# Latent attention: rotating the context inside the attention block instead of in a stage ahead of it

### Which function is being tuned?

```python
def _L1_xattn_ref(hidden_q, kv_c, Wq, w_kc_q, w_kc_kv, W_qr, W_kr, Wo):
    # hidden_q (2, 256, 512), kv_c (2, 4096, 128); 16 heads, K = 128, D_C = 128, D_CQ = 384, R = 64
    q_hk = (hidden_q @ Wq.T).reshape(Bv, Sv, H, K)
    q_big = jnp.einsum('bshk,hkq->bshq', q_hk, w_kc_q)
    q_big = _apply_rope(q_big, sin_q[None, :, None, :], cos_q[None, :, None, :])
    kv_r = _apply_rope(kv_c, sin_k[None], cos_k[None])    # x * cos + rotate_half(x) * sin
    q_r = jnp.einsum('bshq,hqr->bhsr', q_big, W_qr)
    k_r = jnp.einsum('bld,hdr->bhlr', kv_r, W_kr)
    scores = jnp.einsum('bhsr,bhlr->bhsl', q_r, k_r)
    attn = jax.nn.softmax(scores, axis=-1)
    ctx_c = jnp.einsum('bhsl,bld->bhsd', attn, kv_r)
    ctx_lat = jnp.einsum('bhsd,hkd->bhsk', ctx_c, w_kc_kv)
    return ctx_lat.transpose(0, 2, 1, 3).reshape(Bv, Sv, H * K) @ Wo.T
```

### What was edited?

The context block goes. Its work moves into the attention block, in the same rounds of 512 keys. The raw context, the tables and the intermediate rows no longer have two buffers each: they are loaded for all rounds into the memory that `kvT_hi`, `kvT_lo` and `kv_hl` will hold, and each round is overwritten in place. The 8 rounds of batch 0 stand between the pieces of group 0's query side and between the peeks, which now go through the keys chunk by chunk and use two banks instead of four. The 8 rounds of batch 1 stand one in each of the groups 0 to 7: products and sum in steps 9 and 10 of the group ahead (the first one in steps 1 and 2 of group 0), the split in steps 11 and 13, the transposes and copies in steps 7 and 8, through `Gb`. The residue of the split moves from VectorE to GpSimd. The context's columns are reordered on the host (even ones first), and the two weights that meet them likewise.

```diff
     with ExitStack() as outer:
         mo = Mem(nc, outer, "la")
+
+        with ExitStack() as inputs:
+            mi = Mem(nc, inputs, "in")
+            raw_all, table_all = (mi.sb(n, [P, BATCH * KEYS]) for n in ("raw_all", "table_all"))
+            rows_all = mi.sb("rows_all", [P, kv_tiles, 2 * DL])
         kvT_hi, kvT_lo = (mo.sb(n, [P, BATCH * KEYS], F32R) for n in ("kvT_hi", "kvT_lo"))
         kv_hl = mo.sb("kv_hl", [P, kv_tiles, 2 * DL], F32R)
-
...
+
+            def turned_in(G, s):
+
+                if G == 0 and s in (1, 2):
+                    return EARLY, s - 1
+                if G + EARLY + 1 < ROUNDS and s in (TURN, TURN + 1):
+                    return EARLY + G + 1, s - TURN
+                return None, None
...
-                sp.dma_start(cosq[:, :, :], dram["cos_q"].rearrange("(c p) s -> p c s", p=P)).then_inc(tables, 16)
-                sp.dma_start(sinq[:, :, :], dram["sin_q"].rearrange("(c p) s -> p c s", p=P)).then_inc(tables, 16)
...
                 load_wq(0)
+                load_rows(0, loaded[0])
                 load_wkc(0)
+                load_rows(1, loaded[1])
+                sp.dma_start(cosq[:, :, :], dram["cos_q"].rearrange("(c p) s -> p c s", p=P)).then_inc(tables, 16)
+                sp.dma_start(sinq[:, :, :], dram["sin_q"].rearrange("(c p) s -> p c s", p=P)).then_inc(tables, 16)
+                for n in range(2, EARLY):
+                    load_rows(n, loaded[n])
                 load_wkv(0)
...
-                sp.wait_ge(S["qhk_ps"], 2)
+                for n in range(EARLY, ROUNDS):
+                    load_rows(n, rest_loaded)
+                sp.wait_ge(S["qhk_ps"], 2)
+                load_wq(2)
...
+                def across(n, k, dst):
+
+                    for t in range(RT):
+                        last = nc.tensor.transpose(dst[:, t * P:(t + 1) * P],
+                                                   rows_of(n, k)[:, t, :].bitcast(F32), g.ident[:, :])
+                    last.then_inc(S["tp_ps"], 1)
+
+                def early_rows(n):
+                    pe.wait_ge(S["klo_ready"], n + 1)
+                    if n >= 2:
+                        pe.wait_ge(S["tp_copied"], 2 * (n - 1))
+                    for k in range(2):
+                        across(n, k, g.bank[2 * k + n % 2])
+
+                def first_peeks(c):
+                    pe.wait_ge(S["tp_copied"], 2 * EARLY if c == EARLY - 1 else 2 * c + 1)
+                    for t in range(QT):
+                        n = c * QT + t
+                        if n >= 2:
+                            pe.wait_ge(S["max_done"], n - 1)
+                        peek(0, n, g.bank[t] if c == EARLY - 1 else MX[n % 2])
...
-                    t, c = n // (KEYS // CH), n % (KEYS // CH)
+                    t, c = n % QT, n // QT
...
-                pe.wait_ge(tables, 32)
                 project(0, 0)
                 project(0, 1)
                 widen(0, range(QC))
+                early_rows(0)
+                early_rows(1)
                 narrow(0)
+                early_rows(2)
                 absorb(0)
+                early_rows(3)
                 pe.wait_ge(S["qh_done"], 1)
-                for n in range(CHUNKS):
-                    if n >= 4:
-                        pe.wait_ge(S["max_done"], n - 3)
-                    peek(0, n, g.bank[n % 4])
-                    if n == 8:
+                for c in range(EARLY):
+                    first_peeks(c)
+                    if c + 4 < EARLY:
+                        early_rows(c + 4)
+                    if c == 3:
                         pe.wait_ge(S["ql_done"], 1)
                         project(1, 0)
                         project(1, 1)
+                pe.wait_ge(S["max_done"], CHUNKS - QT)
...
+                    if G + EARLY < ROUNDS and s in (ACROSS, ACROSS + 1):
+                        if s == ACROSS:
+                            if behind:
+                                pe.wait_ge(S["added"], 4 * G)
+                            else:
+                                pe.wait_ge(S["ql_done"], 2)
+                            pe.wait_ge(S["khi_ready"], EARLY + G + 1)
+                        else:
+                            pe.wait_ge(S["klo_ready"], EARLY + G + 1)
+                            pe.wait_ge(S["tp_copied"], 2 * (EARLY + G) + 1)
+                        across(EARLY + G, s - ACROSS, Gb)
...
-                            if behind:
+                            if G + EARLY < ROUNDS:
+                                pe.wait_ge(S["tp_copied"], 2 * (EARLY + G + 1))
+                            else:
                                 pe.wait_ge(S["added"], 4 * G)
-                            else:
-                                pe.wait_ge(S["ql_done"], G + 2)
...
+                def high_rows(n):
+                    act.wait_ge(S["kv_roped"], n + 1)
+                    nc.scalar.copy(rows_of(n, 0), roped_of(n)).then_inc(S["khi_ready"], 1)
+
+                def keep_rows(n, k, src):
+                    act.wait_ge(S["tp_ps"], 2 * n + k + 1)
+                    nc.scalar.copy((kvT_hi, kvT_lo)[k][:, n * RT * P:(n + 1) * RT * P], src[:, :])\
+                      .then_inc(S["tp_copied"], 1)
...
                 keep_projection(0)
+                high_rows(0)
+                high_rows(1)
+                early_keep(0)
+                high_rows(2)
+                early_keep(1)
                 keep_narrow(0)
+                early_keep(2)
+                high_rows(3)
                 keep_high(0)
+                early_keep(3)
+                for n in range(4, EARLY):
+                    high_rows(n)
+                    early_keep(n)
                 keep_projection(1)
...
+                    if G + EARLY < ROUNDS and s in (ACROSS, ACROSS + 1):
+                        keep_rows(EARLY + G, s - ACROSS, Gb)
+                    if G == 0 and s == 3:
+                        high_rows(EARLY)
+                    if G + EARLY + 1 < ROUNDS and s == HIGH:
+                        high_rows(EARLY + G + 1)
...
+                def cosines(n):
+                    pool.wait_ge(*(loaded[n], 48) if n < EARLY else (rest_loaded, 48 * (ROUNDS - EARLY)))
+                    nc.gpsimd.tensor_tensor(twins(roped_of(n)), twins(raw_of(n)),
+                                            table_of(n, 0).unsqueeze(2).broadcast_to((P, RT, 2, HD_)), ALU.mult)\
+                        .then_inc(S["cos_done"], 1)
+
+                def low_rows(n):
+                    pool.wait_ge(S["khi_ready"], n + 1)
+                    nc.gpsimd.tensor_tensor(rows_of(n, 1), roped_of(n), rows_of(n, 0).bitcast(F32), ALU.subtract)\
+                        .then_inc(S["klo_ready"], 1)
+
+                for n in range(EARLY):
+                    cosines(n)
+                    if n:
+                        low_rows(n - 1)
+                low_rows(EARLY - 1)
...
+                    r, half = turned_in(G, s)
+                    if half == 0:
+                        cosines(r)
+                    if G == 0 and s == 4:
+                        low_rows(EARLY)
+                    if G + EARLY + 1 < ROUNDS and s == HIGH + 2:
+                        low_rows(EARLY + G + 1)
                     pool.wait_ge(S["e_ready"], n + 1)
...
+                def sines(n):
+                    dve.wait_ge(*(loaded[n], 48) if n < EARLY else (rest_loaded, 48 * (ROUNDS - EARLY)))
+                    q = HD_ // 2
+                    for k in range(2):
+                        last = V.tensor_tensor(twins(turned_of(n))[:, :, :, k * q:(k + 1) * q],
+                                               twins(raw_of(n))[:, :, :, (1 - k) * q:(2 - k) * q],
+                                               table_of(n, 1)[:, :, k * q:(k + 1) * q].unsqueeze(2)
+                                               .broadcast_to((P, RT, 2, q)), ALU.mult)
+                    last.then_inc(S["sin_done"], 1)
+
+                def add_rows(n):
+                    dve.wait_ge(S["sin_done"], n + 1)
+                    dve.wait_ge(S["cos_done"], n + 1)
+                    V.tensor_tensor(roped_of(n), roped_of(n), turned_of(n), ALU.add).then_inc(S["kv_roped"], 1)
...
+                early_rows(0)
+                early_rows(1)
                 dve.wait_ge(tables, 32)
                 rope_cos(0)
                 rope_sin(0)
+                early_rows(2)
                 rope_swap(0)
                 rope_last(0)
+                early_rows(3)
                 low_query(0)
-                for n in range(CHUNKS):
-                    chunk_max(0, n, g.bank[n % 4])
+                early_rows(4)
+                for c in range(EARLY):
+                    first_maxima(c)
+                    if c + 5 < EARLY:
+                        early_rows(c + 5)
                 row_max(0)
...
+                    r, half = turned_in(G, s)
+                    if half == 0:
+                        sines(r)
+                    if half == 1:
+                        add_rows(r)
...
```

(74 more changed lines are left out.)

### What does the profiler show before the change?

How to read it: one execution, slowest core, us unless ns; L and a number is a source line. 1 busy time by engine, 2 the same in 40 slices (tenths; PEclk the granted TensorE clock), 3 DMA queues, 4 the chain that set the end, 5 groups by cost and what they waited for, 6 DMA issues and landing times. The chain is left out here.

```text
span 2973.5 us, 35247 instructions
## 1 busy us (share of the span) xinstructions
PE 2621.4 (88%) x11992; PEld 1900.4 (64%) x11996; DVE 1848.6 (62%) x3215; ACT 1262.9 (42%) x1792; POOL 1088.3 (37%) x774
## 2 busy tenths in 40 slices
PE   7979999999987689999469999999999999978946
PEld 4746777877775345555347777777777777744723
DVE  3736665556641244443568888888888888732767
ACT  3522222222211022222227777777777777742522
POOL 0011111101100044444207666666766777750002
PEclk8879998899977799999669999999999999978878
DMA  1011000000000379999420100001001000004000
GB/s 53 0 60 43 29 15 29 29 15 30 29 15 0 115 206 266 272 268 265 128 69 27 31 26 27 25 26 32 26 25 33 25 29 25 11 7 177 0 7 15
DMA packets 87672, 186.79 MB, mean 63 GB/s; under 512 B 12963, under 2 KB 32547, under 8 KB 87024
## 3 DMA queue, kind: packets, MB, share of 16 engines
q1 hardware_dynamic: 72864, 158.47, 17.0%
q0 software_dynamic: 14672, 26.50, 4.2%
HBM read 171.82 MB, written 21.50 MB: 65 GB/s over the span
## 5 line engine op out<-in xcount | busy, mean ns | idle before, releaser
L2529 DVE TENSOR_TENSOR lh_lo<-lh_e,lh_hi 128x1024 fp32r<-128x1024 f32 x256 | 446.6, 1745 | 40.1 <-ACT lh_e L2399 39.9
L2459 POOL TENSOR_TENSOR lh_acc<-lh_acc,lh_e 128x512 f32<-128x512 f32 x240 | 355.6, 1482 | 285.2 <-ACT lh_e L2399 275.0
L2462 POOL TENSOR_TENSOR lh_acc<-lh_acc,lh_e 128x512 f32<-128x512 f32 x240 | 387.0, 1612 | 18.8
L2510 DVE TENSOR_REDUCE lh_nmx<-psum 128x1 f32<-128x512 f32 x512 | 332.3, 679 | 81.6 <-PE psum L2224 81.6
L2396 ACT ACTIVATE lh_hi<-psum 128x1024 fp32r<-128x1024 f32 x256 | 262.2, 1024 | 247.4 <-PE psum L2242 247.3
L2390 ACT COPY psum<-lh_mrow 128x1024 f32<-128x1024 f32 x256 | 261.5, 1022 | 6.7
L2399 ACT ACTIVATE lh_e<-psum 128x1024 f32<-128x1024 f32 x256 | 260.9, 1019 | 3.7 <-POOL lh_acc L2462 3.7
L2253 PE MATMUL psum<-lh_hi,la_kv_hl 128*128 128x512 f32 x512 | 242.3, 473 | 0.5 <-ACT lh_cxT L2405 0.5
L702 PE MATMUL psum<-g_xT,dn_w 128*128 128x512 f32 x384 | 205.4, 665 | 20.6 <-DVE dn_A L1251 14.2
L1605 PE MATMUL psum<-moe_gu,moe_xgT 128*128 128x384 f32 x512 | 183.8, 503 | 31.9 <-issue 18.8
L2240 PE MATMUL psum<-lh_qh,la_kvT_hi 128*128 128x512 f32 x512 | 202.8, 396 | 0.0
(11 more groups left out here) (378 smaller groups left out, 5269.7 us busy)
## 6 DMA issues: line engine op xcount, KB each, us to landing
moe_gu<-in_L_ffn_gate_up SPq DMA_DIRECT2D x64, 768.0 KB, 5.7
moe_wd<-in_L_ffn_w_down SPq DMA_DIRECT2D x64, 384.0 KB, 10.5
dn_w<-in_L_attn_W_heads SPq DMA_DIRECT2D x16, 1024.0 KB, 5.4
lh_r<-in_L_xattn_Wq SPq DMA_DIRECT2D x16, 512.0 KB, 3.4
lh_r<-in_L_xattn_Wo SPq DMA_DIRECT2D x16, 512.0 KB, 3.5
lh_r<-in_L_xattn_w_kc_q SPq DMA_DIRECT2D x16, 384.0 KB, 3.2
kv_raw<-in_ctx SPq DMA_DIRECT2D x16, 256.0 KB, 2.7
ffnw_up<-in_L_ffn_up SPq DMA_DIRECT2D x1, 4096.0 KB, 21.8
```

Of the source, the lines that this page charges most:

```text
L2459: nc.gpsimd.tensor_tensor(a, a, e[n % 2][:, 0, :], ALU.add).then_inc(S["summing"], 1)
L2462: nc.gpsimd.tensor_tensor(a, a, e[n % 2][:, 1, :], ALU.add).then_inc(S["summed"], 1)
L2510: V.tensor_reduce(nmx[:, t, c:c + 1], src[:, :], AX.X, ALU.max, negate=True).then_inc(S["max_done"], 1)
L2529: V.tensor_tensor(lo[n % 2][:, :, :], e[n % 2][:, :, :], hi[n % 2][:, :, :].bitcast(F32), ALU.subtract).then_inc(S["lo_ready"], 1)
```

### What were the times without the change?

| what | us |
|---|---|
| time, median of 3 runs (lowest, highest) | 2984.04 (2968.43, 2985.78) |
| profiled execution's own time | 2975.2 |
| its span in the trace | 2973.5 |
| first load of the context block issued at | 1451.84 |
| first load of the attention block issued at | 1507.55 |
| first product of the attention block on TensorE at | 1514.70 |
| row maximum of group 0 (L2516) at | 1557.47 |
| next layer norm begins at | 2665.72 |
| busy over the span: TensorE, VectorE, ScalarE, GpSimd | 2621.4, 1848.6, 1262.9, 1088.3 |

### Did it help?

Faster: a run takes 0.77% less time than it did.

The changed kernel takes 2953.42 us (median of 6 runs, 2945.56 to 2957.51) where the kernel before took 2976.64 us (median of 6, 2968.43 to 2985.78; the three runs of the table above, with a median of 2984.04, are among them): a ratio of 0.9923 with a 95% interval of 0.9905 to 0.9940, or about 23 us less. The profiled execution's own time is 2957.51 us, its span 2955.5 us.

What follows compares the result with a forecast made beforehand. The prediction took TensorE to bound the attention's steady part, and VectorE and a serial query chain the stretch ahead. 40 us gained less 23 gave 17 off the median, a few more for low earlier runs: 2962 us, range 2940 to 2982.

Steps and rivals of the forecast that it cites:

- the lead-in: From the first context load to group 0's row maximum: 105.6 us before, predicted to become 66 us, about 40 us gained.
- the wait between the two blocks: Between the context block and the attention block; predicted to be removed from the stretch, with no size of its own.
- 46 us of VectorE's work: Ahead of group 0's row maximum: 19 us for 8 rounds, 19 us for 32 maxima, some 8 us of query rotation.
- 4 us for the first loads: At the start of the stretch before group 0's row maximum: an estimate of 4 us added to VectorE's work.
- 8 us of waiting for the query chain: Before group 0's row maximum, in the serial query side: an estimate of 8 us of waiting.
- 5 us at the second group's projection: Before group 0's row maximum, at the second group's projection: an estimate of 5 us added.
- 3 us for peeks in two banks: Before group 0's row maximum: an estimate of 3 us added for peeks with two banks.
- the give-back: In the groups carrying batch 1's rounds: 23 us of the 40 us gain lost again.
- The transposes' term: On TensorE in the groups: 16 transposes at 3.68 us, about 1.8 us per round, 15 us over 8 groups at most.
- The stall: In steps already carrying three maxima and a residue: VectorE's added 2.4 us per round cost 1 us each, 8 us.
- The strongest way to a slower kernel: In the groups: nothing of a batch 1 round overlaps, some 8.6 us each, 69 us against 40, 3013 us; slower given 0.05.
- a net gain of 17 us: Whole kernel: 40 us gained ahead of group 0's row maximum less 23 us given back, taken from the median before.

### Why was the prediction right, and which of its terms were off?

The main cause of the measured outcome: the stretch ahead of the first group's row maximum (the lead-in) got 38.85 us shorter, and the groups got 17.41 us longer. By the runs, taking batch 1's 8 rounds out of the lead-in is worth 28.0 us there (113.65 us with all 16 rounds in a row in the new form, 85.65 with batch 0's 8), putting batch 0's rounds between the pieces of the query side is worth 18.9 us (85.65 to 66.78), and the new form by itself (rounds in place, the residue on GpSimd, peeks in two banks) costs 8.0 us (105.63 before to 113.65). In that form the wait between the two blocks did go, as the prediction had it, by 7.65 us (11.47 to 3.82), but slower rounds used it up. What the groups give back takes most of batch 1's 28.0 us again: with batch 1's rounds in the groups and batch 0's in a row ahead of the query side, the kernel took 2973.36 us, 0.9984 of before (0.9964 to 1.0004).

- The prediction put the lead-in at 66 us, from 105.6, and it is 66.78. Its terms were 46 us of VectorE's work (measured 44.87), 4 us for the first loads (7.56), 8 us of waiting for the query chain (7.5), 5 us at the second group's projection (4.3) and 3 us for peeks in two banks (2.0 of other waits for peeks). The first loads were underrated by 3.6 us, and four small misses the other way made up for it; that the sum is so close is in part luck.
- The prediction put the give-back at 23 us, 15 of it transposes on TensorE "at most if the full clock doesn't shorten them" and 8 of it a stall of 1 us per round. The groups' stretch grew by 17.41 us. The transposes' term was mis-sized: the prediction took 3.68 us for 16 transposes from a stretch with a granted clock of 0.50 (1500.00 to 1514.70, the lower of the clock's two levels), and in the groups, at 1.00, TensorE's busy time grew by 8.45 us (1087.24 to 1095.69) and not by 15. Both levels stand in the traces: 8 transposes in a row take 1.97 us at a granted clock of 0.50 (in the kernel before, from 1499.55), and 1.09 us at 1.00 in the changed kernel's lead-in (from 1468.91).
- The stall was right in kind and size: TensorE's idle time in the groups' stretch grew by 8.96 us (21.01 to 29.97), because the two sine products came between a residue and three maxima. With the work of a round moved to the steps where VectorE waited for the next query, that idle time was 20.73 us, and the kernel took 2940.69 us, against 2953.42 for the changed kernel. What the prediction fed into it was too small: it gave VectorE 2.4 us per round, and VectorE's work in the groups grew by 27.4 us (893.84 to 921.21), 3.4 per round.
- The strongest way to a slower kernel, a round of which nothing overlaps, at 8.6 us per group, didn't come: a plain group with a round costs 2.1 us, of which 1.2 go when the round's products only change place (70.68 to 69.45).
- The forecast of 2962 us came from a net gain of 17 us (40 less 23), taken from a median before of 2984.04 us, and some 5 us more because the lowest runs before were lower. By medians the gain is 2976.64 - 2953.42 = 23.2 us, 6.2 more than 17; in the two traces the net is 38.85 - 17.41 = 21.4 us, so what was missing is mostly the transposes' term, 6.5 us too high. The other 2.4 us of the 8.6 between forecast and result are the start: six runs of the kernel before have a median 7.4 us below that of the three that it started from. The time fell within the range, and within 1%, the likeliest case named.

What stays open: that the new form's rounds are slower because the residue moved from VectorE to GpSimd is read from the trace, and no kernel was run with the residue moved back. Nor was one run with the peeks in four banks, so their part of the new form's cost isn't separated from that of the clock, which during the peeks was 0.63 with all rounds in a row and 0.80 before.

### What carries over to other kernels?

Work that is moved out of a serial lead-in into a loop that TensorE fills is paid at TensorE's price at the loop's clock, plus a stall if it lands in a step where another engine is late: look for the step in which that engine waits (here VectorE, 4.0 us at the start of each group), and put it there. Work that is spread between the pieces of a dependency chain can pay twice: here it filled a wait of 10.7 us, and batch 0's rounds took VectorE 9.7 us less when they no longer ran back to back beside GpSimd's. And a part's cost taken from a stretch at half clock can be far too high for the same part at full clock: here 1.84 us for 8 transposes, where a group grew by 1.04 us of TensorE's time.

### What did the runs show of the hardware?

VectorE and GpSimd held each other up, by about a whole instruction at a time. In the kernel with 16 rounds in a row the same pair of sine products takes 0.75 us where GpSimd waits and 2.90 us where GpSimd has instructions of its own in hand, and the sum takes 0.69 or 1.63 us. The rows of GpSimd for the same moments:

```profile
1491.22 1.78 POOL L2466 TENSOR_TENSOR la_kv_hl<-in_rows_all,la_kv_hl 128x512 fp32r<-128x512 f32 x1 [1.28 <-ACT la_kv_hl L2403]
1492.97 1.45 POOL L2460 TENSOR_TENSOR in_rows_all<-in_raw_all,in_table_all 128x512 f32<-128x512 f32 x1
1494.38 1.44 POOL L2466 TENSOR_TENSOR la_kv_hl<-in_rows_all,la_kv_hl 128x512 fp32r<-128x512 f32 x1
```

GpSimd waits for 1.28 us up to 1491.22, and the short pair, 0.74 us from 1490.41, falls into that wait; the long pair runs from 1491.80 to 1494.70, beside GpSimd's three rows. GpSimd loses time as well: its residue takes 1.78 us there, and 1.27 in the changed kernel's lead-in (from 1470.82). In the groups the pair takes 2.92 us too, beside GpSimd's additions (`lh_acc`, 2.14 us from 1785.27 and 1.29 from 1787.55), so the stall behind it may in part be this collision; no run took it away. The Trainium skill, page "SBUF — State Buffer", section "Who interferes with whom", says that a VectorE instruction with two inputs in SBUF contends with a GpSimd instruction that reads SBUF, that the pair of ports they share is an exclusive lock, and that the order of issue decides who blocks; by that rule long and short products should stand side by side like this, and the trace agrees, with 2.90 against 0.75 us.
